# A batch-pipelined retention, attention and mixture-of-experts block: the batch loop written out

## The chip, the core and the metric

One core of a Trainium2 chip runs the whole kernel in one launch. The metric is the device time of the core in microseconds (us), as the median of several runs. The core has five engines with an instruction stream each: TensorE (PE, and PEld for its weight loads), VectorE (DVE), ScalarE (ACT), GpSimd (POOL) and SyncE (SP), which here only issues DMAs. A "q" behind an engine's name marks its sequencer: what it does without its arithmetic, such as waits, register operations, branches and DMA issues.

## The reference, cut to what matters

The input x has 16 batches of 512 tokens with 128 features, all float32. Batches don't depend on each other.

```
xn = layernorm(x)
s  = retention(xn)           # 16 heads: rotary q and k, decay mask, group norm,
                             # silu gate, output projection
X  = xn + attention(rmsnorm(xn)) @ wo            # 16 heads of width 8, softmax
h2 = rmsnorm(X)
w  = top-2 of 8 experts by softmax(h2 @ router_w)
g  = silu(X + shared_swiglu(h2) + sum_e w_e * swiglu_e(h2))
out = x + s * g
```

## The kernel before, in words

`build` writes one program per engine, each inside a block of its own. All of them call the helper `iterations(eng, iteration)` (L298), which sets the order of batches. An `iteration` is a software-pipelined step over three batches at once: part A is the projections, row maxima and retention of batch i, part Bs is the attention of batch i - 1 up to its router, and part C is the experts of batch i - 2. The first two iterations and the last three are written out, since parts are missing there. Iterations 2 to 14 are one body in a hardware loop, `Fori(2, B - 1)` at L302, on each of the five engines, with its own counter register and its own compare-and-branch. No barrier stands at the loop's end; engines stay in step through semaphores only.

Semaphores are never reset. A `Signal` counts up by a fixed number per batch, and a wait for "step k of batch b" compares with `b * per + k` (`Signal.at`). In the written-out iterations b is a Python number and the wait has a constant. In the loop b comes from the loop's register, so the sequencer works the sum out in registers ahead of the wait (for example L610 in TensorE's scores, L881 in VectorE's row maxima, L1151 in ScalarE's exponentials). DMA addresses of x, out and the spill buffers `d_xn` and `d_s` come from the same register.

In the middle of each iteration stands a section of 16 steps, one per head. In a step TensorE makes attention scores of batch i - 1 (from `akx`, `aqx`), scores for the row maxima of batch i (from `akp`, `aqp`), retention products, and one slice of the experts' "gate", "up" and "down" products of batch i - 2. ScalarE takes two exponentials (L1152) and an expert tanh (L1213), VectorE two row maxima (L882), the mask product of the retention (L843) and two products for the experts (L977, L983), and GpSimd one weighting (L1362).

Around the end of an iteration the next batch is prepared: its projections, then on TensorE the last expert products, `gate(b, 1)` and `up(b, 1)`. The queries and keys are split in a high and a low part (L808 on VectorE). SyncE spills the parts to memory (`slot_qk`, L356), waits for these spills to land, and loads them back in slots (L361, four DMAs into `aqp` and four into `akp`). It then writes the combine weights (L421), from which ScalarE's queue broadcasts rows (L1202) once `w_spilled` tells that they have landed.

An iteration begins on TensorE with `keys_transposed` and `gated_transposed` (both L440), `states`, `retention_out`, and then the waits ahead of the 16 steps, of which `slot_a` is for the slotted queries and keys:

```
if A:
    pe.wait_ge(*slot_a.count(i, slot_a.per))
    pe.wait_ge(*bank_read(f"st{NT - 2}", i))
    pe.wait_ge(*krm_done.count(i, 1))
```

On VectorE it begins with the copy at L826 (in `states`) and, after the state sums, `retention_out` (L873), which TensorE's first scores wait for. ScalarE begins with `slot_keys` (L1115), `yT_copy` (L1129), the first two broadcasts (L1202), `gate_tanh` (L1123), and then the 16 steps.

Of the kernel before, what the change touches and what calls it, by code (L numbers as in the profile page):

```python
# [32 lines left out]
B, S, D = 16, 512, 128  # L33
# [91 lines left out]
def build(nc, ins, tabs, out):  # L125
    with ExitStack() as ctx:
# [171 lines left out]
        def iterations(eng, iteration):  # L298

            iteration(0, True, False, False)  # L300
            iteration(1, True, True, False)
            with eng.Fori(2, B - 1) as i:  # L302
                iteration(i, True, True, True)
            iteration(B - 1, True, True, True, last=True)
            iteration(B, False, True, True)
            iteration(B + 1, False, False, True)
# [7 lines left out]
        def _(sp):  # L314
# [107 lines left out]

            slot_qk(0)
            iterations(sp, iteration)
            sp.wait_ge(stored.sem, 16 * B)

        @block.tensor
        def _(pe):
# [299 lines left out]
            pe.wait_ge(scaled.sem, 2)  # L729
            pe.wait_ge(split.sem, 6)  # L730
            iterations(pe, iteration)

        @block.vector
        def _(v):
# [335 lines left out]
            values_gates(0, range(NT))  # L1071
            prepare_weights()
            iterations(v, iteration)

# [349 lines left out]
```

## Time and profile before

| what | value |
|---|---|
| median of 3 runs | 2511.35 us (2501.13 to 2516.16) |
| the profiled execution's own time | 2522.12 us |
| its span, first to last instruction | 2520.4 us |
| mean granted TensorE clock | 0.921 |
| busy share: PE, DVE, ACT, POOL | 87%, 65%, 39%, 31% |
| chain that ended last: PE, issue, DVE, POOL | 58%, 22%, 10%, 5% |
| one batch in the loop | some 146 us |

All rows come from one profiled execution. Busy shares are means over stages with different limits, and a busy TensorE isn't one at its peak. In the timeline a row has its start in us from the span's start, its length in us, engine, line, operation, what is written and read, how many are merged in it, and in brackets how long the engine was idle before it and which instruction ended that. "issue" in such a bracket means that no releaser was found for the wait. In the chain of waits "issue" is time in which the engine waited for nothing that the profile shows.

### The profile page before, as it was taken

How to read it: one execution, taken by the hardware profiler on the slowest of the kernel's cores; microseconds unless marked ns; L12 is line 12 of the kernel's file. 1: busy time of each engine (PE TensorE's matmuls, PEld its weight loads, DVE VectorE, ACT ScalarE, POOL GpSimd, SP SyncE). 2: the span in 40 equal slices, each digit the busy share in tenths (PEclk: the TensorE clock that was granted, in tenths of full speed). 3: DMA queues.
4: the chain of work that ended last, by engine and by line, in shares of the span. 5: the costliest groups of instructions: out<-in, count | busy, mean ns of one | idle time of the engine just before them, and what ended most of it. 6: DMA issues, size and time to landing. Idle time of an engine off the chain costs nothing.

```text
span 2520.4 us, 42140 instructions
## 1 busy us (share of the span) xinstructions
PE 2191.4 (87%) x14064; PEld 1180.5 (47%) x14064; DVE 1632.7 (65%) x2811; ACT 992.5 (39%) x1573; POOL 769.0 (31%) x756
## 2 busy tenths in 40 slices
PE   3879898998979899897979989797998979898976
PEld 2544454454545454454545445454544545454432
DVE  5645576666767676676767667576776757676233
ACT  1024344353434444343434434344443434443531
POOL 0212233241423324142422414242251424233212
PEclk8565799999999999999999989899998999998989
DMA  6020303113040311304030130403013040401110
GB/s 194 1 65 1 116 19 99 47 57 85 22 125 22 100 42 59 84 22 125 22 112 30 61 85 18 125 22 112 30 61 85 18 125 22 121 21 57 36 36 29
DMA packets 94325, 158.21 MB, mean 63 GB/s; under 512 B 9248, under 2 KB 38688, under 8 KB 90016
## 3 DMA queue, kind: packets, MB, share of 16 engines
q1 hardware_dynamic: 75680, 121.79, 16.4%
q10 hardware_dynamic: 18432, 33.56, 4.4%
q8 instruction: 136, 2.23, 0.4%
q14 instruction: 77, 0.63, 0.1%
HBM read 82.71 MB, written 39.06 MB: 48 GB/s over the span
## 4 chain that ended last, share of the span: by engine, by line
PE 58%; issue 22%; DVE 10%; POOL 5%; ACT 2%; DMA 1%; DVEq 1%; POOLq 0%; SPq 0%; ACTq 0%
PE psum L434 56%; POOL hid L1362 2%; POOL gn L1336 1%; DVE mx L882 1%; PE psum L440 1%; PE psum L575 1%; DVE rsc L843 1%; ACT arena L1152 1%; DVE rot L800 1%; POOL rs L1353 1%; POOL rot L1328 1%; DVE hid L977 1%; DVE arena L922 0%; DVEq L790 0%; DVE hid L983 0%
## 5 line engine op out<-in xcount | busy, mean ns | idle before, releaser
L1152 ACT ACTIVATE arena<-psum 128x1024 f32<-128x1024 f32 x512 | 525.2, 1026 | 891.2 <-PE psum L434 891.2
L882 DVE TENSOR_REDUCE mx<-psum 128x2 f32<-128x1024 f32 x512 | 625.4, 1222 | 274.0 <-PE psum L434 273.1
L1362 POOL TENSOR_TENSOR hid<-hid,wbc 128x512 f32<-128x512 f32 x256 | 340.1, 1328 | 1366.3 <-DVE hid L983 1366.3
L434 PE MATMUL psum<-hid,w_down 128*128 128x512 f32 x576 | 315.9, 635 | 1.3 <-POOL hid L1362 1.3
L434 PEld LDWEIGHTS psum<-qd,krm 32*128 32x128 f32 x2048 | 290.9, 202 | 12.8
L434 PE MATMUL psum<-qd,krm 32*128 32x128 f32 x2048 | 295.0, 287 | 0.0
L977 DVE SCALAR_TENSOR_TENSOR hid<-hid,psum 128x512 f32<-128x512 f32 x288 | 197.2, 685 | 149.7 <-ACT hid L1213 149.7
L434 PE MATMUL psum<-aqx,akx 26*128 26x512 f32 x1024 | 264.1, 512 | 31.5 <-issue 11.8
L434 PEld LDWEIGHTS psum<-aqx,akx 26*128 26x128 f32 x1024 | 97.5, 187 | 404.7 <-issue 355.5
L434 PE MATMUL psum<-arena,vt 128*26 128x512 f32 x2048 | 284.7, 629 | 2.1 <-ACT Os L1160 1.8
L434 PE MATMUL psum<-akp,aqp 24*128 24x512 f32 x1024 | 273.3, 529 | 12.1 <-DVE mx L882 10.9
L983 DVE TENSOR_TENSOR hid<-hid,psum 128x512 f32<-128x512 f32 x288 | 197.9, 687 | 38.6 <-PE psum L434 34.8
L1213 ACT ACTIVATE hid<-psum 128x512 f32<-128x512 f32 x288 | 172.6, 599 | 86.9 <-PE psum L434 86.5
L1336 POOL TENSOR_TENSOR gn<-gn,neghalf 128x16 f32<-128x16 f32 x64 | 185.8, 2904 | 57.4 <-DVE gn L867 52.7
L843 DVE TENSOR_TENSOR rsc<-psum,causal 128x512 f32<-128x512 f32 x256 | 174.4, 681 | 9.1 <-PE psum L434 8.6
L434 PE MATMUL psum<-h_hi,w_gate_hi 128*128 128x512 f32 x288 | 150.4, 522 | 15.8 <-DVE hid L983 11.7
L434 PE MATMUL psum<-h_hi,w_up_hi 128*128 128x512 f32 x288 | 142.7, 495 | 11.5 <-DVE hid L977 11.3
L434 PEld LDWEIGHTS psum<-hid,w_down 128*128 128x128 f32 x576 | 91.6, 190 | 57.9 <-issue 51.4
L434 PE MATMUL psum<-h_lo,w_gate_hi 128*128 128x512 f32 x288 | 115.6, 401 | 0.0
L434 PE MATMUL psum<-h_hi,w_gate_lo 128*128 128x512 f32 x288 | 115.4, 401 | 0.0
L434 PE MATMUL psum<-h_hi,w_up_lo 128*128 128x512 f32 x288 | 115.0, 399 | 0.0
L434 PE MATMUL psum<-rsc,vr 128*17 128x128 f32 x2048 | 112.0, 293 | 3.4 <-DVE rsc L843 3.4
(177 smaller groups left out, 2715.1 us busy)
## 6 DMA issues: line engine op xcount, KB each, us to landing
wbc<-d_w ACTq DMA_DIRECT2D x128, 256.0 KB, 3.3
aqx<-aqp SPq DMA_DIRECT2D x16, 1024.0 KB, 4.5
akx<-akp SPq DMA_DIRECT2D x16, 1024.0 KB, 8.6
aqp<-d_aq SPq DMA_DIRECT2D x64, 192.0 KB
akp<-d_ak SPq DMA_DIRECT2D x64, 192.0 KB
d_aq<-aq_hi SPq DMA_DIRECT2D x32, 256.0 KB, 3.0
d_ak<-ak_hi SPq DMA_DIRECT2D x32, 256.0 KB, 3.7
x_in<-in_x SPq DMA_DIRECT2D x16, 256.0 KB, 8.8
```

The lines of the kernel that those rows point to most:

```text
L434: return pe.matmul(o, l, r, start=start, stop=stop, **kw)
L440: ins_ = pe.transpose(bankof(use)[0:rows, i * P:(i + 1) * P], src(i), ident[:])
L575: ins_ = pe.transpose(bankof(f"T{g}")[:, k * P:(k + 1) * P], Os[:, k * P:(k + 1) * P], ident[:])
L800: v.scalar_tensor_tensor(rot[:, n, :], bankof(use), colb[:, n:n + 1], tab[:], ALU.add, ALU.mult).then_inc(*read(use))
L843: v.tensor_tensor(rsc[:, h % 2, :].rearrange(cs, c=NT), bankof(use).rearrange(cs, c=NT), causal[:].unsqueeze(1).to_broadcast([P, NT, P]), ...
L882: v.tensor_reduce(mx[:, i, h:h + 2], pair(use), AX_X, ALU.max).then_inc(*read(use))
L977: v.scalar_tensor_tensor(t, t, 1.0, bankof(f"ga{u}"), ALU.add, ALU.mult).then_inc(*read(f"ga{u}"))
L983: v.tensor_tensor(t, t, bankof(f"up{u}"), ALU.mult).then_inc(*read(f"up{u}"))
L1152: a.activation(PT[:, k:k + 2, :], pair(use), ACT.Exp).then_inc(*read(use))
L1213: a.activation(hid[:, u % 3, :], bankof(f"ga{u}"), ACT.Tanh, scale=0.5).then_inc(th2.sem, 1)
L1336: p.tensor_tensor(factor, var, neghalf[:, 0:NT * HG].rearrange("p (c m) -> p c m", c=NT), ALU.pow).then_inc(gnp.sem, 1)
L1362: p.tensor_tensor(t, t, wbc[:, e % WB, :], ALU.mult).then_inc(hidw.sem, 1)
```

## The change

The loop over batches 2 to 14 is written out in Python, on all engines. Each batch has its own instructions, its counter is a number, and all waits and DMA addresses have constants. The body of `iteration` is untouched.

```diff
             iteration(0, True, False, False)
             iteration(1, True, True, False)
-            with eng.Fori(2, B - 1) as i:
+            for i in range(2, B - 1):
                 iteration(i, True, True, True)
             iteration(B - 1, True, True, True, last=True)
             iteration(B, False, True, True)
```

## Rows read from the trace of the kernel before

**Rows 1.** The page: chain that ended last, shares by engine.

```profile
PE 58%; issue 22%; DVE 10%; POOL 5%; ACT 2%; DMA 1%; DVEq 1%; POOLq 0%; SPq 0%; ACTq 0%
```

**Rows 2.** Chain in order of time, first and twelfth jump: start us, us, what.

```profile
438.29 8.55 issue
...
2048.03 8.30 issue
```

**Rows 3.** The loop's line: duration ns min/median/max, first and last start us.

```profile
L302 PEldq COMPARE_BRANCH  x13: 83/7782/8865, 436.3 to 2193.2; - x13
...
L302 DVEq COMPARE_BRANCH  x13: 55/63/72, 438.2 to 2195.1; - x13
```

**Rows 4.** Timeline at the first jump (before batch 3).

```profile
441.28 0.66 PE L440 MATMUL psum<-ident,rot 128*128 128x128 f32 x4 [4.08 <-issue]
...
447.05 0.69 DVE L826 COPY rot<-psum 128x512 f32<-128x512 f32 x1 [8.22 <-issue]
```

**Rows 5.** Timeline at the fourth jump (before batch 6).

```profile
873.52 1.58 SPq L361 DMA_DIRECT2D aqp<-d_aq  x4
...
875.78 0.42 PE L434 MATMUL psum<-h_hi,w_up_hi 128*128 128x512 f32 x1
...
884.78 1.11 PE L440 MATMUL psum<-ident,rot 128*128 128x128 f32 x4 [8.12 <-issue]
...
892.58 0.50 PE L434 MATMUL psum<-aqx,akx 26*128 26x512 f32 x2 [0.88 <-DVE s_out L873]
...
893.12 1.03 ACT L1152 ACTIVATE arena<-psum 128x1024 f32<-128x1024 f32 x1 [3.12 <-PE psum L434]
```

**Rows 6.** Timeline of VectorE: first two mask products of batch 14, then of 15.

```profile
2068.04 0.68 DVE L843 TENSOR_TENSOR rsc<-psum,causal 128x512 f32<-128x512 f32 x1
...
2074.20 0.68 DVE L843 TENSOR_TENSOR rsc<-psum,causal 128x512 f32<-128x512 f32 x1
...
2208.09 0.68 DVE L843 TENSOR_TENSOR rsc<-psum,causal 128x512 f32<-128x512 f32 x1
...
2214.30 0.68 DVE L843 TENSOR_TENSOR rsc<-psum,causal 128x512 f32<-128x512 f32 x1
```

**Rows 7.** Timeline of the entry to batch 2 (loop entered, no jump).

```profile
290.89 1.58 SPq L361 DMA_DIRECT2D aqp<-d_aq  x4
...
292.34 0.49 PE L434 MATMUL psum<-h_hi,w_up_hi 128*128 128x512 f32 x1
...
302.69 0.79 PE L434 MATMUL psum<-aqx,akx 26*128 26x512 f32 x2 [3.03 <-DMA akp<-d_ak]
...
309.38 0.69 DVE L843 TENSOR_TENSOR rsc<-psum,causal 128x512 f32<-128x512 f32 x1 [0.44 <-PE psum L434]
...
317.26 0.68 DVE L843 TENSOR_TENSOR rsc<-psum,causal 128x512 f32<-128x512 f32 x1
```

**Rows 8.** Timeline of the entry to batch 15 (loop left, no jump).

```profile
2190.95 1.58 SPq L361 DMA_DIRECT2D aqp<-d_aq  x4
...
2193.21 0.42 PE L434 MATMUL psum<-h_hi,w_up_hi 128*128 128x512 f32 x1
...
2202.62 0.50 PE L434 MATMUL psum<-aqx,akx 26*128 26x512 f32 x2 [2.48 <-issue]
2202.62 0.82 ACTq L1202 DMA_DIRECT2D wbc<-d_w  x2
...
2204.58 1.00 ACT L1152 ACTIVATE arena<-psum 128x1024 f32<-128x1024 f32 x1
```

**Rows 9.** What touches the tile akp: landing of its DMAs.

```profile
DMA to landing us min/median/max: 6.8/8.6/8.9
```

**Rows 10.** Windows: length, busy PE, PEld, DVE, ACT, POOL, granted clock, DMA, GB/s.

```profile
303.00:305.00 2.00, 2.00 (x7) 1.27 (x6) 1.23 (x1) 0.88 (x1) 0.00 (x0) 0.50 0.95 307
2204.00:2206.00 2.00, 2.00 (x4) 0.47 (x2) 0.43 (x1) 2.00 (x3) 0.00 (x0) 0.50 0.70 227
2208.00:2210.00 2.00, 2.00 (x15) 0.54 (x14) 2.00 (x4) 0.00 (x0) 0.51 (x1) 1.00 0.00 0
```

**Rows 11.** A wait's line on TensorE's sequencer: duration ns min/median/max.

```profile
L610 PEldq ALU_OP  x455: 32/32/36, 306.4 to 2192.4; - x152
```

## The prediction

> **What bounds the kernel now.** I read the page first, then the chain of waits, then the branch's own line, then the timeline where one batch ends and the next begins. The share line of the chain names TensorE's matmuls (56%) and, next, "issue" (22%): time in which an engine waited for nothing that the profile shows [rows 1]. That is what a change of program text could touch, so the question is where in a batch it lies. Followed in order of time, the chain has one long piece of issue at each end of a loop pass, 8.55 us at the first and 8.30 us at the twelfth [rows 2]; a piece of about 8 us stands at all twelve places where the loop jumps back (the loop has 13 passes, the last one falls through). The branch's line says which engines: on TensorE's sequencer the thirteen compare-and-branch instructions took 83 ns at the least (the one not taken) and 8.9 us at the most, while on VectorE they took 0.06 us each [rows 3]. VectorE's stall stands behind its branch instead. At one jump TensorE comes back after an idle 4.08 us, but VectorE's first copy starts only after 8.22 us of issue, so the later of the two decides [rows 4]; at another TensorE itself is 8.12 us late [rows 5]. So both lose about 8 us at every jump, side by side.
>
> **The jump's price for a batch.** I count a batch from the second mask product of its 16-step section to that of the next. From batch 2 to batch 14 that is (2074.20 - 317.26) / 12 = 146.41 us [rows 6, 7]. From batch 14 to batch 15 there is no jump taken, and the code of batch 15 is already straight-line, with waits on constants: 2214.30 - 2074.20 = 140.10 us [rows 6]. The difference is 6.31 us, not 8.3. This is the pair of rows nearest to the changed kernel, and it says that about 2 us of each stall is given back. Where, the timeline shows. With the jump, TensorE's first score matmul comes 892.58 - 875.78 = 16.80 us after the last "up" product of the batch before, and it waits for VectorE's sum; ScalarE's first exponential follows 0.54 us later [rows 5]. Without it the same matmul comes 2202.62 - 2193.21 = 9.41 us after that product, but 2.48 us of this are idle time with no engine as releaser, and the exponential follows 1.96 us later, behind two DMA issues of ScalarE's queue [rows 8].
>
> **What is late next: the slotted keys.** The waits that the code has at that place are for the DMAs that bring queries and keys back into slots, issued by SyncE at the end of the pass before; in the other straight-line entry, of batch 2, the trace names one of them as the releaser (3.03 us idle, akp<-d_ak) [rows 7]. They take up to 8.9 us to land [rows 9]. Their issue starts 2.26 us ahead of that "up" product both in a looped pass (873.52 against 875.78) and before batch 15 (2190.95 against 2193.21) [rows 5, 8], so this queue doesn't feel the jump and will not come earlier: now it lies hidden under the stall, afterwards it sets the start of the scores. The same holds for ScalarE's two issues, which wait for the combine weights' spill.
>
> **Part by part.** (a) Twelve jumps taken go, and the stalls of TensorE and VectorE with them: less 12 x 6.31 = 75.7 us if each entry is like batch 15's. (b) The other bound is batch 2's entry, also straight-line up to the scores: from its last "up" product at 292.34 to its second mask at 317.26 are 24.92 us, against 2214.30 - 2193.21 = 21.09 us for batch 15 [rows 6 to 8]. It is 3.83 us worse, which would leave 6.31 - 3.83 = 2.48 us per jump, 29.8 us in all. It has two causes. The keys' issue starts 1.45 us ahead of the product instead of 2.26 us [rows 7, 8], and the scores start 10.35 instead of 9.41 us behind it (0.94 us). The remaining 2.89 us are TensorE's clock: after the idle stretch it is at 1.2 GHz (granted 0.50) in both batches, but in batch 2 it stays there so long that the first step still takes 7.88 us (309.38 to 317.26), where a step takes 6.16 to 6.21 us in batches 14 and 15 [rows 6, 7, 10]. (c) I take 0 for the keys, since looped passes issue them at batch 15's offset, and 1.0 us for the clock: between 0 and 2.89, nearer to batch 15, whose idle stretch before the scores (2.5 us) is the shorter one and is what the changed kernel will repeat. That gives 6.31 - 1.0 = 5.3 us per jump, 12 x 5.3 = 64 us. (d) The sums for waits: on one of TensorE's wait lines alone 455 register additions of 32 ns are made, 35 in each pass [rows 11]. I cost their removal at nothing. The cover is the wait itself, since a sequencer adds while its engine works off what is queued; the proof is the step of the 16-step section, 6.16 us with them (batch 14) and 6.21 us without (batch 15) [rows 6]. If that cover were gone (waits already fulfilled when reached), one line would cost 35 x 0.032 = 1.1 us a batch, 15 us over thirteen; the bound on the other side is nothing. (e) Nothing else moves: DMAs, their order and sizes, and all arithmetic stay. DMA addresses that were worked out from the batch number become constants; SyncE's issues start at the same offset in both kinds of pass, so that is nothing as well. Batches 0, 1, 15 and the two drains keep their code.
>
> Sum: -64 us for (c), 0 for (d) and (e). Against the profiled execution's own 2522.12 us that is 2458 us. That execution is 10.8 us above the median of the three runs shown, 2511.35 us, and above the highest. The jumps are themselves uneven (4.08 or 8.12 us on TensorE [rows 4, 5]) and may well be the source of that spread; then part of the 10.8 us is gone with them. From the median the sum is 2447 us, and I forecast **2450 us**, 2.4% less.
>
> **A rule against it.** TensorE's branch took up to 8.9 us, and VectorE waited 8.22 us behind its own [rows 3, 4]. The Trainium skill's page "Advanced Engine Details and Errata", section "Control Flow Timing", puts a compare-and-branch at about 108 ns; by that alone twelve jumps would be worth 1.3 us and the change nothing. The trace agrees only where the branch falls through (83 ns). The page "Runtime: NRT & Kernel Launch", section "Instruction fetch mechanics", says why: a taken branch to a target outside the small instruction memory has to fetch it, while code in a straight line is fetched ahead. No row here shows a fetch as such.
>
> **The rivals.**
> - *The clean gain.* Each entry is as batch 15's or better, the clock recovers before it matters, and some of the additions of (d) were exposed: -76 to -91 us, 2420 to 2435 us. For it: batch 15. Against it: the clock was at 0.50 in both straight-line entries. Chance 0.14.
> - *Batch 2's entry everywhere.* A new wait for keys and a slow clock through the first step: -30 us, 2481 us. For it: it is the only entry whose batch before had the same straight code for SyncE. Against it: its keys were issued late, and no other pass shows that. Chance 0.16.
> - *The stall only moves.* If the jump itself is cheap and the 8.3 us are the price of code that an engine reaches anew, thirteen copies of the body pay it in every batch still: 2511 us. Against it: batch 15 is new code, and after its fall-through TensorE had no such gap [rows 8]. The Trainium skill's page "Runtime: NRT & Kernel Launch", section "Instruction fetch mechanics", has the step from one block of straight code to the next mostly hidden, and batch 15 agrees. Chance 0.04.
> - *Slower: the clock stays down.* The stall, oddly, puts the slow clock in front of the scores, where the work waits for others anyway; without it the clock falls as the 16 steps begin. A slow step costs 7.88 - 6.16 = 1.72 us [rows 6, 7], so a batch that stayed at 1.2 GHz through all 16 would lose 27.5 us. From 64 / 27.5 = 2.3 such batches in thirteen on, the gain is eaten; with six the time is 2511 - 64 + 165 = 2612 us. For it: the clock did fall in both entries. Against it: it was back at 1.00 by 2208 us in batch 15 [rows 10], and steps in the loop are even. Chance 0.03.
>
> **How the numbers follow.** The forecast has 0.63, around 2450 us. Faster by over 0.5% (about what a measurement of this kernel can tell from no change, 12.6 us) are the forecast, the clean gain and batch 2's entry: 0.63 + 0.14 + 0.16 = 0.93. Within 0.5% is the moved stall, 0.04; slower the clock, 0.03. The range goes from 2425 us, the clean gain of 76 us taken from the lowest run, 2501 us, to batch 2's entry everywhere, 2482 us; outside are the last two rivals and the tails of the first.
>
> **What would show it.** No "issue" of 8 us in the chain between batches, and no compare-and-branch at all. Masks 140 to 142 us apart from batch 2 to batch 15, and steps still 6.16 us. TensorE's first score matmul 9.4 us after the last "up" product in every batch, idle 2 to 3 us before it, released by the key DMAs. A granted clock of 0.50 there for some microseconds, of changing length. The forecast is wrong if gaps of 4 us or more on TensorE or VectorE remain with no releaser, if steps shorten (then the additions did cost), or if the scores start later than 10.4 us after that product.

## The result, and the profile after

The kernel with batches 2 to 14 written out takes **2439.5 us** (median of 4 runs, 2435.4 to 2451.9), against 2510.1 us for the kernel before on the same chip (4 runs, 2501.1 to 2516.2). The ratio is 0.973, with a 95% interval of 0.968 to 0.978: 2.7% faster, where 2.4% was forecast. The profiled execution took 2436.5 us, its span is 2434.7 us, and it has 36,346 instructions where the one before had 42,140.

The page of the changed kernel: busy times, two of the DMA queues (packets, MB, share of 16 engines), and the chain's shares by engine.

```profile
PE 2166.4 (89%) x14064; PEld 1156.7 (48%) x14064; DVE 1614.6 (66%) x2811; ACT 977.6 (40%) x1573; POOL 768.4 (32%) x756
...
q8 instruction: 112, 1.84, 0.3%
q14 instruction: 60, 0.49, 0.1%
...
PE 71%; DVE 12%; issue 7%; ACT 5%; DMA 2%; POOL 2%; SPq 1%; DVEq 1%; ACTq 0%; POOLq 0%
```

TensorE does the same 14,064 matmuls. "Issue" has fallen from 22% of the chain to 7%, and TensorE's share has risen from 58% to 71% [rows 1]. The two queues of the kind "instruction" are the ones to remember: they come back below.

The chain in order of time, where batch 11 gives way to batch 12 (start us, us, what):

```profile
1691.32 1.32 issue
1692.64 7.49 PE psum L434 x33
```

The pieces of 8 us of issue [rows 2] are gone at all twelve places. At this entry only a piece of 1.32 us is left with no releaser.

The timeline of the changed kernel: VectorE's second mask product of batch 2; the entry to batch 11; the entry to batch 12; the first two mask products of batch 15.

```profile
304.20 0.68 DVE L843 TENSOR_TENSOR rsc<-psum,causal 128x512 f32<-128x512 f32 x1
...
1546.64 0.39 PE L434 MATMUL psum<-h_hi,w_up_hi 128*128 128x512 f32 x1
...
1554.56 0.50 PE L434 MATMUL psum<-aqx,akx 26*128 26x512 f32 x2 [1.18 <-DVE s_out L873]
...
1565.45 0.68 DVE L843 TENSOR_TENSOR rsc<-psum,causal 128x512 f32<-128x512 f32 x1
...
1681.37 1.58 SPq L361 DMA_DIRECT2D aqp<-d_aq  x4
...
1683.52 0.49 PE L434 MATMUL psum<-h_hi,w_up_hi 128*128 128x512 f32 x1
...
1684.30 0.60 PE L440 MATMUL psum<-ident,rot 128*128 128x128 f32 x4
...
1692.64 0.58 PE L434 MATMUL psum<-aqx,akx 26*128 26x512 f32 x2 [2.06 <-issue]
1692.67 0.81 ACTq L1202 DMA_DIRECT2D wbc<-d_w  x2
...
1694.63 1.00 ACT L1152 ACTIVATE arena<-psum 128x1024 f32<-128x1024 f32 x1
...
1704.32 0.68 DVE L843 TENSOR_TENSOR rsc<-psum,causal 128x512 f32<-128x512 f32 x1
...
2119.47 0.68 DVE L843 TENSOR_TENSOR rsc<-psum,causal 128x512 f32<-128x512 f32 x1
...
2126.70 0.68 DVE L843 TENSOR_TENSOR rsc<-psum,causal 128x512 f32<-128x512 f32 x1
```

Read it against [rows 4, 5]. The key transposes come 0.78 us after the last "up" product, not 9.00 us. The first score matmul comes 9.12 us after it (batch 12) or 7.92 us (batch 11), not 16.80 us. What it now waits for fits the DMAs of the slotted queries and keys: over batches 2 to 15 the issue of the first of them lies 1.4 to 3.7 us ahead of the "up" product, and the scores start 11.3 to 12.1 us after that issue whatever that offset is (batch 12: 1692.64 - 1681.37 = 11.27 us). This trace names no releaser there; that of e2, below, does.

The windows of the changed kernel at the entry to batch 12 (length, busy PE, PEld, DVE, ACT, POOL, granted clock, DMA share, GB/s):

```profile
1689.52:1691.52 2.00, 1.06 (x10) 0.87 (x8) 1.07 (x2) 0.00 (x0) 0.00 (x0) 1.00 0.81 177
1691.52:1693.52 2.00, 0.88 (x5) 0.56 (x6) 0.21 (x1) 0.00 (x0) 0.00 (x0) 0.85 0.94 305
1693.52:1695.52 2.00, 2.00 (x5) 1.15 (x4) 1.01 (x1) 1.86 (x2) 0.00 (x0) 0.50 0.99 290
1695.52:1697.52 2.00, 2.00 (x13) 1.04 (x12) 1.20 (x2) 1.16 (x3) 0.00 (x0) 0.80 0.37 130
```

TensorE idles from 1690.58 to 1692.64, then its granted clock falls to 0.50 (1.2 GHz) just as the 16 steps begin. In the kernel before it fell at all twelve jumps too, but under the stall: 3.0 to 6.1 us after the "up" product, and it was back at full before the scores, which came at 16.5 us or later.

**Where the time came from.** From the second mask of batch 2 to that of batch 15 are 2126.70 - 304.20 = 1822.5 us. Before they were 2214.30 - 317.26 = 1897.0 us [rows 6, 7]. So 74.5 us were saved over the twelve jumps, 6.2 us each: from batch 2 to batch 14 a batch takes 140.17 us where it took 146.41. The 16-step section keeps its length (second mask to the last one 88.6 us, before 88.7 us); nearly all of the gain is between the last "up" product and the second mask: 21.61 us on average over batches 3 to 14, before 27.66 us, 12 x 6.05 = 72.6 us. The two profiled spans differ by more, 85.7 us. Of the rest 13.1 us lie ahead of the second mask of batch 2 (317.26 against 304.20), in code that both kernels have alike; there the granted clock of the stretch from 150 to 250 us was 0.61 before and 0.68 after. That place differs between executions whatever the loop is: the second mask of batch 2 came at 303.10 and 320.81 us in two kernels below that keep a loop (e5, e6) and at 312.07 us in one without a jump (e1). So I don't count it to the change. The tail takes 1.9 us back. The medians differ by 70.6 us.

### The profile page after: what moved, and what is told of

It reads as the page before. It is cut to its first block, busy times and chain, and to the rows that moved or that the text cites. A ratio compares the mean times of both kernels' runs of the same rounds, so it can differ in the third digit from the quotient of the medians.

```text
span 2434.7 us, 36346 instructions
## 1 busy us (share of the span) xinstructions
PE 2166.4 (89%) x14064; PEld 1156.7 (48%) x14064; DVE 1614.6 (66%) x2811; ACT 977.6 (40%) x1573; POOL 768.4 (32%) x756
## 4 chain that ended last, share of the span: by engine, by line
PE 71%; DVE 12%; issue 7%; ACT 5%; DMA 2%; POOL 2%; SPq 1%; DVEq 1%; ACTq 0%; POOLq 0%
PE psum L434 67%; DVE mx L882 2%; PE psum L575 2%; PE psum L440 1%; DMA d_w<-rows_T 1%; ACT arena L1152 1%; DVE rot L800 1%; DVE hid L977 1%; ACT arena L1181 1%; POOL hid L1362 1%; DVE rsc L843 1%; POOL rs L1353 1%; DMA d_ak<-ak_hi 1%; ACT hid L1213 1%; DVE hid L983 1%
## 5 line engine op out<-in xcount | busy, mean ns | idle before, releaser
L434 PE MATMUL psum<-hid,w_down 128*128 128x512 f32 x576 | 322.8, 647 | 1.3 <-POOL hid L1362 1.3
L434 PE MATMUL psum<-h_hi,w_gate_hi 128*128 128x512 f32 x288 | 156.0, 542 | 15.8 <-DVE hid L983 11.7
L434 PE MATMUL psum<-h_lo,w_up_hi 128*128 128x512 f32 x288 | 115.2, 400 | 0.0
```

The costliest lines, as they stand in the source:

```text
L434: return pe.matmul(o, l, r, start=start, stop=stop, **kw)
```

## The experiments

Each was timed beside the kernel before on the same chip. There are three groups, each on a chip of its own: for e1 to e4 the kernel before had a median of 2511.4 us, for e5 to e8 2515.4, for e9 to e12 2516.1. Differences between kernels of different groups, and those to the changed kernel's 2439.5 us, carry these few microseconds with them; the ratios are each to the kernel before on the same chip. "After" in the table is the written-out kernel. "Up to mask" is the mean time from the last "up" product to the second mask product over batches 3 to 14.

| kernel | what differs | median us | ratio [95%] | up to mask us |
|---|---|---|---|---|
| before | loop | 2511 to 2516 | 1 | 27.66 |
| after | written out | 2439.5 | 0.973 [0.968, 0.978] | 21.61 |
| e1 | 13 loops of one pass | 2434.6 | 0.968 [0.964, 0.972] | 21.36 |
| e2 | loop, branch hinted | 2445.9 | 0.973 [0.970, 0.976] | 21.38 |
| e3 | TensorE alone written out | 2519.2 | 1.003 [1.001, 1.004] | |
| e4 | VectorE alone written out | 2478.8 | 0.988 [0.983, 0.993] | |
| e5 | loop of two batches a pass | 2469.1 | 0.982 [0.980, 0.984] | |
| e6 | ScalarE, GpSimd, SyncE written out | 2510.7 | 0.998 [0.996, 1.000] | |
| e7 | after, a quarter of the slot loads | 2381.7 | 0.947 [0.945, 0.949] | 17.90 |
| e8 | after, spills waited for apart, weights' spill early | 2417.4 | 0.961 [0.959, 0.963] | 20.14 |
| e9 | after, spills waited for apart | 2406.5 | 0.957 [0.953, 0.960] | 19.28 |
| e10 | after, weights' spill early | 2481.8 | 0.986 [0.982, 0.989] | 24.49 |
| e11 | e8, first head group loaded first | 2381.8 | 0.946 [0.942, 0.950] | 17.93 |
| e12 | e11's edits on the loop | 2462.3 | 0.978 [0.972, 0.983] | 25.41 |

**e1: no jump, one copy for each batch by another way.**

```diff
-            for i in range(2, B - 1):
-                iteration(i, True, True, True)
+            for k in range(2, B - 1):
+                with eng.Fori(k, k + 1) as i:
+                    iteration(i, True, True, True)
```

> Each of batches 2 to 14 is a hardware loop of its own with one pass: straight code, but the batch number sits in a register, so all register sums, register waits and register DMA addresses of before stay, and no branch is ever taken. Jump theory (the whole gain is the twelve taken jumps): 2436 to 2452 us, as the written-out kernel; batches 140.2 us apart, no gap without releaser of 4 us or more. Sums theory (constants give a part of the gain, 15 us or more): 2455 us or later, and steps of the 16-step section longer than 6.16 us.

2434.6 us, as the written-out kernel. But it has only 195 instructions more than that one: with a single pass the batch number is known, and the sums were folded into constants. So it shows once more what no jump is worth, and says nothing of the sums. e2 does.

**e2: the loop and its sums kept, the branch announced at the head of the body.**

```diff
-            with eng.Fori(2, B - 1) as i:
+            with nc.Fori(2, B - 1, engines=..., hint_back_edge=True) as i:
```

2445.9 us, 65.5 us under the 2511.4 of its group (the change gave 70.6), with every one of the 6,032 register additions still there. The loop's line in e2 (duration ns min/median/max, first and last start us):

```profile
L302 PEldq BRANCH_PREFETCH_HINT  x13: 31/31/45, 296.3 to 1974.0; - x13
...
L302 PEldq COMPARE_BRANCH  x13: 80/216/261, 435.2 to 2115.3; - x13
```

The branch takes TensorE 0.22 us instead of 7.78 us [rows 3]. And the DMA queues of e2 from 435 to 2100 us (packets, MB, share) have no line of the kind "instruction" at all:

```profile
q1 hardware_dynamic: 49851, 84.66, 17.2%
q10 hardware_dynamic: 13824, 25.17, 5.1%
```

where the kernel before has, in the same stretch:

```profile
q8 instruction: 103, 1.69, 0.4%
q14 instruction: 58, 0.48, 0.1%
```

So the jump back in the kernel before fetches program text through DMA queues, pass after pass; q8 brings TensorE's and q14 mainly VectorE's (writing out VectorE alone, e4, leaves q8 at 137 packets and takes q14 from 77 to 37; TensorE alone, e3, takes q8 from 136 to 112 and leaves q14). With the hint no such packet moves in the passes. That the engines then use the text of the pass before again is the reading left; no row shows it.

e2 enters its batches like the written-out kernel, and its trace names the wait that was "issue" there: in ten of the batches 3 to 14 the first score's releaser is the keys' load, 2.0 us of idle time on average. Its entry to batch 12:

```profile
1692.44 0.42 PE L434 MATMUL psum<-h_hi,w_up_hi 128*128 128x512 f32 x1
...
1701.56 0.50 PE L434 MATMUL psum<-aqx,akx 26*128 26x512 f32 x2 [1.94 <-DMA akp<-d_ak]
```

In the other two (batches 5 and 11), where the queries' issue is the earliest (3.8 and 3.9 us ahead of the product), it is VectorE's sum.

The one place where the hint is wrong is the fall-through into batch 15. The timeline of e2 there:

```profile
2116.36 0.60 PE L440 MATMUL psum<-ident,U 128*128 128x128 f32 x4
...
2124.69 1.12 PE L440 MATMUL psum<-ident,U 128*128 128x128 f32 x4 [7.72 <-issue]
...
2126.75 0.44 DVE L831 TENSOR_TENSOR state<-psum,bd 128x272 f32<-128x272 f32 x1 [8.44 <-PE psum L434]
```

One stall of 7.72 us, on TensorE, in place of twelve. Batch 15 then stands 144.31 us behind batch 14 where it stood 140.10 us before [rows 6], some 4 us for it. What is left between e2 and the written-out kernel is nothing that a measurement of this kernel can tell, so the additions cost nothing that shows.

**e3 and e4: which engine's stall decides.** One engine is written out, the others keep the loop (the list of engines is shortened here).

```diff
+            if eng.engine in [...]:
+                for i in range(2, B - 1):
+                    iteration(i, True, True, True)
+            else:
+                with eng.Fori(2, B - 1) as i:
+                    iteration(i, True, True, True)
```

> Only TensorE's thirteen passes are written out, the other four engines keep the loop. Jump theory with two stalls side by side: VectorE is still 8.2 us late at each jump, its copy starts 10.7 us after the last up product, and the scores 16 to 18 us after it as before: 2495 to 2525 us, next to no gain. If TensorE's stall is the one that counts, 2440 to 2460 us.

> Only VectorE's thirteen passes are written out. Jump theory: TensorE's own stall of 4 or 8 us stays. With 8 us the scores start 16 to 17 us after the up product as before, with 4 us some 12.5 us after it, so between 2450 us (all short) and 2511 us (all long), most likely 2475 to 2505 us. If VectorE's stall is the one that counts, 2440 to 2450 us.

e3 gains nothing: 2519.2 us. Timeline of e3 before batch 4:

```profile
579.70 0.60 PE L444 MATMUL psum<-ident,rot 128*128 128x128 f32 x4
...
589.61 0.69 DVE L830 COPY rot<-psum 128x512 f32<-128x512 f32 x1 [8.13 <-issue]
```

TensorE is ready 0.73 us after the "up" product, and then waits for VectorE, which comes 8.13 us late. e4 gains 32.6 us, 46% of the whole. Timeline of e4 before batch 5:

```profile
718.62 1.11 PE L444 MATMUL psum<-ident,rot 128*128 128x128 f32 x4 [7.82 <-issue]
719.77 0.69 DVE L830 COPY rot<-psum 128x512 f32<-128x512 f32 x1 [7.28 <-PE psum L444]
```

Here VectorE waits for TensorE. In e4 TensorE's stall is uneven (keys transposed 3.3 to 9.4 us after the "up" product), while in e3 VectorE's copy comes 9.8 to 10.8 us after it every time; so writing out VectorE gives a part, and writing out TensorE alone gives nothing. The two stalls lie side by side, and the full gain needs both.

**e5: half the jumps.**

```diff
-            with eng.Fori(2, B - 1) as i:
+            with eng.Fori(2, B - 2, 2) as i:
                 iteration(i, True, True, True)
+                iteration(i + 1, True, True, True)
+            iteration(B - 2, True, True, True)
```

> Batches 2 to 13 in a loop whose body holds two batches (six passes, five jumps taken instead of twelve), batch 14 written out. Jump theory: the time is linear in the jumps, 6.3 us each, so 2439 + 5 x 6.3 = 2470 us (2462 to 2480); batches 140 us apart inside a pass and 146 us across a jump. If the stall came with new code rather than with jumps, or by pass length, this would not hold.

2469.1 us. Timeline of e5, the second mask of batches 4, 5, 6 and 7 (a jump ahead of 4 and of 6):

```profile
588.91 0.68 DVE L845 TENSOR_TENSOR rsc<-psum,causal 128x512 f32<-128x512 f32 x1
...
731.95 0.68 DVE L845 TENSOR_TENSOR rsc<-psum,causal 128x512 f32<-128x512 f32 x1
...
878.80 0.68 DVE L845 TENSOR_TENSOR rsc<-psum,causal 128x512 f32<-128x512 f32 x1
...
1018.50 0.68 DVE L845 TENSOR_TENSOR rsc<-psum,causal 128x512 f32<-128x512 f32 x1
```

Across the jump 146.85 us, without it 143.04 and 139.70 us. Over the whole loop the five gaps with a jump are 146.75 us on average and the seven others up to batch 14 are 140.22 us: 6.5 us for a jump. Within one program, on one chip, the price belongs to the jump. Seven jumps fewer gave 46.3 us by the medians, 6.6 us each.

**e6: the other three engines.** The same edit as e3, for ScalarE, GpSimd and SyncE.

> ScalarE, GpSimd and SyncE are written out, TensorE and VectorE keep the loop with their twelve jumps. Jump theory: 2500 to 2520 us, as before. Sums theory: some gain, since these three lose their register sums and SyncE its register addresses.

2510.7 us against 2515.4: within 0.5% of no change. Whatever their jumps cost is hidden. It is this run that says so and not the length of their branches, since VectorE's is just as short and has its stall behind it.

**e7: what the entry costs when the keys are there.** The written-out kernel, in which each of the eight slot DMAs loads head group 0 alone; it leaves out three quarters of the slotted queries and keys, so the other groups work on what lay there.

```diff
-                        sp.dma_start(dst[SLOT * m:SLOT * m + ROWS, :, :].bitcast(F32),
+                        sp.dma_start(dst[SLOT * m:SLOT * m + ROWS, 0:1, :].bitcast(F32),
```

> On the written-out kernel. Leaves out three of four head groups in the eight DMAs that bring slotted queries and keys back (a quarter of the bytes, same number of DMAs). If these DMAs set the start of the scores after the change: the scores start 0.7 to 0.9 us after VectorE's last sum, some 7.8 us after the up product instead of 9.0 on the mean, and the combine weights land earlier, so ScalarE's first exponential follows within 1 us; up to 3 us a batch, 2395 to 2425 us. If they don't set it: 2430 to 2450 us.

2381.7 us, 57.8 us less than the written-out kernel, and more than I had allowed for (2395 us at the lowest). The scores start 7.60 to 7.95 us after the "up" product, straight behind VectorE's sum, the clock no longer falls in the steps, and batches stand 136.1 to 137.3 us apart. So the keys that the jump's stall had covered cost the written-out kernel 3.7 us a batch (21.61 - 17.90 us between the "up" product and the mask). Of that 1.4 us are the later score (9.20 against 7.83 us on average); the other 2.3 us come with the exponential, which follows the score by 2.0 us instead of 0.54, and with the clock, and these two aren't told apart.

**e8, e9, e10: bring the keys earlier in the full kernel.** e9 waits for the queries' spill alone before it loads queries, and for the keys' spill before it loads keys; e10 keeps the one wait but puts the spill of the combine weights (16 KB) between the queries' loads and the keys'; e8 does both. In the diff, of e8, `between()` issues that spill.

```diff
-                sp.wait_ge(*spilled_a.count(b, 96))
-                for src, dst in ((d_aq, aqp), (d_ak, akp)):
+                for src, dst, spilled in ((d_aq, aqp, spilled_q), (d_ak, akp, spilled_k)):
+                    if dst is akp:
+                        between()
+                    sp.wait_ge(*spilled.count(b, 48))
```

> On the written-out kernel. SyncE waits for the spills of the queries alone before it loads them back, then issues the spill of the combine weights, and only then waits for the spills of the keys and loads those. The queries' loads start some 1.2 us earlier, and ScalarE's broadcasts no longer stand behind all slot loads. If the slot loads and the combine weights set the entry: 1 to 2.5 us a batch, 2405 to 2430 us. If SyncE's issue order is not on the path: 2430 to 2450 us.

> On the written-out kernel: SyncE waits for the query spills alone ahead of the query loads, the combine weights' spill stays behind all slot loads. Of the 22 us that both steps together gave, most came in the trace of both from ScalarE's first exponential, which followed the scores by 0.54 instead of 1.96 us. If that is due to the combine weights' place, this one gives little: 2430 to 2440 us, exponential still 1.9 us behind. If it is due to the earlier queries: 2415 to 2425 us.

> On the written-out kernel: one wait for all spills as before, but the combine weights' spill is issued between the query loads and the key loads. If ScalarE's late exponential is due to the combine weights' place in the queue: first exponential 0.54 us after the scores, 1.4 us a batch, 2415 to 2428 us. If not: 2435 to 2445 us.

e8 gave 2417.4 us and looked like a success of both edits. It was not: e9 alone came to 2406.5 us, no worse (on another chip; the two ratios' intervals just overlap, and between the masks of batches 2 and 15 it is 13.2 us shorter), and e10 alone is 42 us worse than the written-out kernel by the medians, 36 us when each is set against the kernel before on its own chip. The expectations of e9 and e10 were both wrong, in opposite directions. Timeline of e10 at the entry to batch 12:

```profile
1725.27 0.49 PE L439 MATMUL psum<-h_hi,w_up_hi 128*128 128x512 f32 x1
...
1730.28 0.81 ACTq L1207 DMA_DIRECT2D wbc<-d_w  x2
...
1736.15 0.79 PE L439 MATMUL psum<-aqx,akx 26*128 26x512 f32 x2 [3.81 <-issue]
1736.98 1.02 ACT L1157 ACTIVATE arena<-psum 128x1024 f32<-128x1024 f32 x1 [4.65 <-PE psum L439]
...
1750.64 0.68 DVE L848 TENSOR_TENSOR rsc<-psum,causal 128x512 f32<-128x512 f32 x1
```

The edit does what I had wanted: ScalarE's broadcasts of the weights are issued 5.01 us after the "up" product, where the written-out kernel issued them at 9.15 us, and the exponential follows the score by 0.83 us, not 1.99. But the score itself comes at 10.88 us, not 9.12, and the second mask at 25.37 us, not 20.80. Windows of e10, columns as above:

```profile
1731.27:1733.27 2.00, 1.07 (x10) 0.88 (x8) 1.08 (x2) 1.06 (x1) 0.00 (x0) 1.00 1.02 195
1733.27:1735.27 2.00, 0.00 (x0) 0.00 (x0) 0.00 (x0) 0.00 (x0) 0.00 (x0) 1.00 1.01 166
```

The two broadcasts of 256 KB now run beside the slot loads. In these two stretches (6 to 10 us after the "up" product) the DMA engines' share is 1.02 and 1.01, where at the same offset it was 0.81 and 0.94 in the written-out kernel, and the slots are full later. TensorE stands idle 3.81 us instead of 2.06, and after that the slow clock lasts longer: over batches 3 to 14 the first step took over 7 us in 9 of 12 (4 of 12 in the written-out kernel, 2 in e9). A part has a plainer cause: the edit also puts the keys' loads behind one more issue on SyncE. They go out 0.37 us ahead of the "up" product on average, where they went out 0.88 us ahead of it, so 0.5 of the 1.3 us by which the average score is later can come from that (10.50 against 9.20 us). For the rest the timelines fit contention with the broadcasts; no run took the broadcasts away, so it is argued, not isolated.

**e11: the first head group first.** e8, with each slot DMA cut in two. Groups 1 to 3 follow on a semaphore of their own, waited for four steps later. The diff is shortened.

```diff
+                        sp.dma_start(dst[..., 0:1, :], src[:, 0:1, :]).then_inc(slot_a.sem, 16)
+                for src, dst in ((d_aq, aqp), (d_ak, akp)):
+                    for m in range(HG):
+                        sp.dma_start(dst[..., 1:G, :], src[:, 1:G, :]).then_inc(slot_r.sem, 16)
...
+                        if n == HG:
+                            pe.wait_ge(*slot_r.count(i, slot_r.per))
```

> On the split-and-early kernel: the eight slot DMAs are cut in the first head group (waited for at the start of the 16 steps) and the other three (waited for at step 4, 25 us later). If the slot loads are what the scores wait for, the entry becomes that of the kernel with a quarter of the bytes: scores 7.6 to 8 us after the up product in every batch, no slow clock in the steps, batches 136 to 137.5 us apart, 2380 to 2392 us. If eight more DMAs cost in the queue or in TensorE's new wait: 2395 to 2420 us.

2381.8 us, the time of e7 with all of the work, as expected: scores 7.6 to 8.0 us after the "up" product at every entry, and no slow clock in the steps. Timeline of e11 at the entry to batch 12:

```profile
1645.28 0.49 PE L444 MATMUL psum<-h_hi,w_up_hi 128*128 128x512 f32 x1
...
1653.22 0.50 PE L444 MATMUL psum<-aqx,akx 26*128 26x512 f32 x2 [0.88 <-DVE s_out L886]
1653.76 1.03 ACT L1166 ACTIVATE arena<-psum 128x1024 f32<-128x1024 f32 x1 [3.33 <-PE psum L444]
...
1663.29 0.68 DVE L856 TENSOR_TENSOR rsc<-psum,causal 128x512 f32<-128x512 f32 x1
```

The score's releaser has a name again, VectorE's sum, and the second mask comes at 18.01 us. It is the fastest version with all of the work: 5.4% under the kernel before, twice the 2.7% of the change alone. Cutting the loads gave 36 us of that on top of e8.

**e12: the same on the loop.** If the stall covers the keys, early keys are worth nothing there.

> The same three steps in the queue, but on the kernel with the hardware loop. If in the loop the slot loads lie hidden under the stall of the jump, they can only help at the three or four entries without a jump: 2490 to 2512 us, 0 to 20 us less than before, where the same edit on the written-out kernel gives some 50. If the two gains simply add up: 2460 us.

Wrong again in its main line: 2462.3 us, 53.8 us less than the loop of before, which is what the other branch, two gains that simply add up, had named. In the profiled executions 28.7 us of the gain lie over the twelve jumps (batch 2 to batch 14), 2.4 us each; 4.2 us are batch 15's entry, and 20.7 us lie ahead of the second mask of batch 2, where there are entries without a jump but where executions differ anyway. The loop's line in e12:

```profile
L302 PEldq COMPARE_BRANCH  x13: 83/4123/4462, 415.5 to 2142.8; - x13
```

The keys' loads were indeed covered at the jumps, but the stall itself has become half as long on TensorE (median 4.12 us, 7.78 before [rows 3]), and VectorE's copy comes at 6.7 to 9.1 us instead of 9.8 to 10.7. The DMA queues suggest why. The kernel before from 1172 to 1174 us (its jump before batch 8, "up" product at 1167.31):

```profile
q1 hardware_dynamic: 207, 0.32, 81.7%
q8 instruction: 1, 0.02, 4.2%
```

and e12 from 1140.9 to 1142.1 us ("up" product at 1139.14):

```profile
q1 hardware_dynamic: 124, 0.23, 73.1%
q8 instruction: 1, 0.02, 4.8%
```

In each a packet of 16 KB for TensorE goes through among the slot loads of q1, but it starts 5.66 us after the "up" product in the one and 1.91 us in the other. From the packets' own records, for all twelve jumps (us after the "up" product):

```
                 TensorE: packet starts   packet ends    engine goes on   end to going on
before           0.18 to 5.84             1.85 to 7.20   3.52 to 9.19     1.54 to 1.99
e12              -0.36 to 1.91            0.84 to 2.84   2.50 to 4.76     1.60 to 1.97
                 VectorE (8 KB)
before           7.62 to 8.25             7.94 to 8.88   9.78 to 10.72    1.79 to 1.84
e12              4.10 to 6.77             4.74 to 7.26   6.70 to 9.06     1.35 to 2.00
```

In 24 jumps each engine goes on 1.35 to 2.00 us after its packet is there, never otherwise. What varies is when the packet starts. A wait for its turn behind the slot loads fits: between the "up" product and the packet queue q1 took 87% of the DMA engines in the kernel before (1167 to 1172 us) and 55% in e12 (1139 to 1140.9 us). But no record says when a packet was asked for, and e12 moved several things at once, so this step is argued.

## Why the prediction was right

**The cause.** The prediction said that both engines lose about 8 us at every jump, side by side, and that the later decides. e3 and e4 showed it: TensorE written out alone gives 0, VectorE alone 32.6 us, all engines 70.6 us, and the three others nothing (e6). The prediction left open what the stall is ("no row here shows a fetch as such"). The rows were there, one line of the DMA part of the page that I had not taken up: the queues of the kind "instruction". e2 takes their packets away and the stall goes with them. The Trainium skill's page "Runtime: NRT & Kernel Launch", section "Instruction fetch mechanics", names the fetch as the reason for such a stall, and the runs agree. The 108 ns of the Trainium skill's page "Advanced Engine Details and Errata", section "Control Flow Timing", are near what TensorE's branch took where it fell through (83 ns), while the hinted one took 216 ns and the plain one 7,782 (medians).

**(a), 6.31 us a jump.** The spacing says 6.2 us over twelve jumps, e5 says 6.5 us within one program. This term was right as it stood.

**(b), batch 2's entry as the other bound.** It was real but not the rule: after the change, entries as bad as that one (24.92 us from "up" to mask) were batches 8 (25.22) and 14 (24.32); the others took 18.8 to 23.1 us. The rival built on it, 2481 us, is out.

**(c), 0 for the keys and 1.0 us for the clock.** This is the term that was mis-sized: -64 us forecast, -74.5 us between the masks and -70.6 us by the medians. Of the 1.0 us a jump next to nothing is left by the spacing (6.31 forecast without it, 6.2 measured) and 0.5 us by the entries. I had laid batch 15's entry under every batch and added the slow clock on top. But the keys' issue doesn't keep that entry's offset of 2.26 us once the loop is gone: it lies 1.4 to 3.7 us ahead of the product, and at two of the entries where it is early (batches 4 and 11) the scores start at 7.8 to 7.9 us, with no slow clock after them and the second mask at 18.8 us. An early issue alone doesn't do it: batches 3 and 15 have one too, and first steps of 9.0 and 7.2 us. The fast entries pay for the slow ones (batches 3, 6, 8 and 14, first step 7.8 to 9.0 us). The mean entry, 21.61 us, is 0.5 us worse than batch 15's 21.09 in the kernel before.

**(d), nothing for the sums.** e2 keeps all of them and stands at the written-out kernel's time; the steps of the section kept their length. Right. (The first steps of 5.7 us in batches 4 and 11 are not the sums: e2 has the same, 5.75 us, with its sums in place.)

**(e), nothing for the other queues.** e6, within 0.5% of no change. Right in time; but that SyncE's issues would stay at one offset was wrong, as (c) says.

**The rivals.** "The stall only moves" is excluded by the masks' spacing. "The clock stays down" had its mechanism, slow first steps in 4 batches of 12, but never beyond the first step: the 88.6 us of the section show it. "The clean gain" began at -76 us; the spacing between masks came within 2 us of it, the median stayed above its 2435 us by 4.5 us.

**The signs.** No gap of 4 us or more without a releaser was left on TensorE or VectorE, and batches stand 140.2 us apart on average, but single ones 138.2 to 143.3 us, wider than the 140 to 142 forecast. The keys' loads as releaser are named in e2's trace. One entry crossed a line that was to mean "wrong": in batch 8 the scores start 10.75 us after the product (10.4 was the limit), with the keys issued latest of all, 1.4 us ahead. It is the kind of entry that (b) named.

**The median against the profiled run.** That part of the 10.8 us between the profiled run of before and the median would go with the jumps was a guess, and the runs don't bear it out: the two profiled executions differ by 13.1 us ahead of the first jump, where the clock was lower before. Why that execution was slow against its own median stays open. From the profiled execution the same sum gives 2458 us, so a part of the closeness of 2450 to 2439.5 us is luck: the step from 2458 to 2447 rests on that guess.

**What the forecast named as late next** was right in kind: the slotted queries and keys. e7 and e11 put a price on it, 58 us, nearly as much again as the change gave.

## What to carry to other kernels

When the chain shows pieces of "issue" behind a loop's branch, look at the DMA queues of the kind "instruction" in the page: if they move text in every pass, a hint on the back edge or straight code removes the stall, and the hint does it with one copy of the body. Price a stall by the spacing of batches with and without it, not by its own length, and test each engine alone, since stalls side by side pay only together. Before moving even a small DMA earlier, ask which large ones wait for it, what they will meet, and what the move puts behind it: here 16 KB sent earlier cost 36 to 42 us. Sending first what is needed first gave 36 us, and some 58 us together with waiting for each spill apart and the earlier weights.

## What the runs showed of the hardware

- Program text comes by DMA, through queues of its own, which the profile counts into the 16 DMA engines' share: a packet of 16 KB for TensorE takes about 1.0 us (median) and one of 8 KB on the other queue 0.4 us. In the loop TensorE's queue moved 103 packets in 1665 us, about 9 a pass. Engines went on 1.35 to 2.00 us after their packet was there. TensorE's packet started 1.0 us (e5, at the least) to 5.8 us (before) after its branch did, and the taken branch took 3.3 us (e5, at the least) to 8.9 us (before). That the difference is a wait behind the kernel's own loads fits e12 and isn't isolated.
- Straight code fetches nearly as much (112 packets on q8 against 136) without a stall that shows, and the hinted loop moves no instruction packet from 435 to 2100 us (29 on q8 in all).
- TensorE's stall shows inside its branch (up to 8.9 us), VectorE's behind it, with 0.06 us for the branch itself. ScalarE's, GpSimd's and SyncE's branches took 0.04 to 0.06 us, and writing them out changed nothing.
- After an idle stretch of 1.4 to 4.3 us ahead of the 16 steps the granted clock went to 0.50 (1.2 GHz) in most entries, for 3.4 us in some and for 6.8, 10.2 or 13.7 us in others; in e9 it did not fall after 1.82 and 1.87 us. What decides between them I can't say from these runs. In e7 and e11, where the idle stretch was 0.88 us at each entry from batch 2 to 15, no fall came in the steps at all; in e9 one came 5.2 us into the steps of batch 2 after the same 0.88 us.
